# Gate product in seven block products, with weight sums on GpSimd and float16 mixes

## Chip, cores, metric

The kernel runs on the 8 cores of one Trainium2 chip. Each core computes 1024 of the 8192 rows of the output (2 sequences of 4096); all weights are read by every core, and nothing is exchanged between cores (a core that starts inside a sequence computes 128 rows ahead of its own to warm up the recurrence). The metric is the device time of the slowest core in microseconds (us). Engines: TensorE (PE in the profile), VectorE (DVE), ScalarE (ACT), GpSimd (POOL) and SyncE (SP), which here only issues DMAs.

## What is computed

```python
xn = layernorm(x)                                # rows of 2048
prev = xn shifted by one row
xk, xv, xr, xg = xn + (prev - xn) * tm_*         # four mixes, one vector each
r, k, v = xr @ Wr.T, xk @ Wk.T, xv @ Wv.T
g = sigmoid(xg @ Wg.T)                           # the gate product
attn = sigmoid(r) * wkv_scan(k, v)
o = (attn * g) @ Wo.T                            # the output product
s = layernorm(o) * ln_g + ln_b
f = silu(xn @ ternary(W).T * scale + bias)       # gated feed-forward
y = x + s * f
```

## The kernel before

Every product is cut into matmuls of a 128x128 stationary block and up to 512 moving columns that accumulate in one of eight PSUM banks; `mm` (L381) records each. Instructions of each engine run in the order in which the program writes them; `P.op` (L53) and `P.dma` (L72) put the waits of an instruction ahead of it in its engine's queue, so everything behind it on that engine waits too. Banks are taken in turn by `next_bank` (L200).

The stages stand one after the other on PE: r, then k and v by channel block with the recurrence on DVE, then the feed-forward product f (L811 to L862, four slabs of 512 output columns, 8 blocks of 128 rows each), the gate product (L924 to L948) and the output product (L989 to L1008).

The gate product: the mix xg lies transposed in `mova` (16 channel blocks of 128 partitions, bfloat16); `g_lerp` (L799) makes it on DVE by `lerp` (L327: a TENSOR_SCALAR at L331, then a SCALAR_TENSOR_TENSOR at L334), spread over the feed-forward stage by `lerp_at`. The weights come as eight units of 256 output channels in the slots of `gslot` (L803), loaded by Pool DMAs (`feed`, L377), which convert float32 to bfloat16. A unit is four tiles of 16 matmuls (2 output blocks by 2 halves of the rows). `g_evict` (L871) takes the sigmoid on ACT (L874) and multiplies it into `att` on DVE (L876).

The output product: for each block `tb` of 128 rows four slabs `s` of Wo, 16 matmuls each. `finish` (L957) makes statistics (L960), multiplies (o - mean) by the gain (L968), and adds the rest into `zt` (L974), which SP stores. Pool prepares each block ahead in `residual` (L913): for each slab `gate_rows` (L887) multiplies the feed-forward result `g2` with ln_b into `hx` (L891) and with ln_g in place (L893), and then `add_x` (L896) adds the rows of x with an accumulating DMA (L87). For blocks 0 and 1 this is done during the gate product with small row loads (`gate_early`, L900). `hx` has three buffers. `lng` and `lnb` are loaded by SP behind the last gate matmul (L953, L954).

Of the kernel before, what the change touches and what calls it, by code (L numbers as in the profile page):

```python
# [16 lines left out]
C = 2048  # L17
# [84 lines left out]
def build_nc():  # L102
# [23 lines left out]
    def at(name, shape, dtype, offset):  # L126
# [3 lines left out]
    mova = at("mova", [128, CH, T_ALL], BF16, A)  # L130
    movb = at("movb", [128, CH, T_ALL], BF16, B)
# [11 lines left out]
    lu = [at("lu0", [128, T_ALL], F16, SMALL), at("lu1", [128, T_ALL], F16, ROWS + 20736)]  # L143
    lq = [lu[0][:, 0:512], lu[0][:, 512:1024], lu[1][:, 0:512], lu[1][:, 512:1024]]
# [7 lines left out]
          for s in range(2)]  # L152
# [31 lines left out]
    bst = [sm("bst%d" % i, 24) for i in range(2)]  # L184
    mv = [sm("mv%d" % i, 2) for i in range(2)]
    sd = [sm("sd%d" % i, 1) for i in range(2)]
    rs = [sm("rs%d" % i, 1) for i in range(2)]
# [623 lines left out]
    lerp_at = {0: (), 1: range(4), 2: range(4, 7), 3: range(7, 16)}  # L811
    t_fend = {}
    for s in range(4):
# [4 lines left out]
        todo += [("l", ic) for ic in lerp_at[s]]  # L818
        if s < 2:
# [51 lines left out]
    def g_evict(b, och, h, tok):  # L871
        k = nsg[0] % 4
        nsg[0] += 1
        t = P.op("ACT", lambda e: e.activation(sg[k][:, :], ps[b][:, :], AF.Sigmoid), tok, sg_free[k])  # L874
        bank_free[b] = t
        sg_free[k] = P.op("DVE", lambda e: e.tensor_tensor(  # L876
            att[:, och, 512 * h:512 * h + 512], sg[k][:, :], att[:, och, 512 * h:512 * h + 512],
            OP.mult), t, t_att[och])
        t_fin[och] = sg_free[k]

    hx_free = [None, None, None]
    t_low = t_ga[15]
    lrow_free = [[t_low, t_low], [t_low, t_low]]
# [3 lines left out]
    def gate_rows(tb, s, gain, offset, *tokens):  # L887

        g = g2[s][:, tb, :]
        dst = hx[tb % 3][:, 512 * s:512 * s + 512]  # L890
        t = P.op("POOL", lambda e: e.tensor_tensor(dst, g, offset, OP.mult),  # L891
                 t_g2[(s, tb)], hx_free[tb % 3], *tokens)
        t_gain[(tb, s)] = P.op("POOL", lambda e: e.tensor_tensor(g, g, gain, OP.mult), t)  # L893
        return t

    def add_x(tb, *tokens):  # L896
        t_hx[tb] = P.dma("POOL", "hx%d" % (tb % 3), hx[tb % 3][:, :],
                         x_d[129 + 128 * tb:257 + 128 * tb, :], *tokens, accum_op=OP.add)

    def gate_early(s):  # L900

        k = s % 2
        t = [P.dma("SP", "lrow%d_%d" % (k, j), lrow[k][j][:, :],
                   rows_d[j:j + 1, 512 * s:512 * s + 512].to_broadcast([128, 512]),
                   lrow_free[k][j], t_f3)
             for j in range(2)]
# [188 lines left out]
```

How the kernel before makes its waits and increments, by code:

```python
        def run(e):  # L60
            for s, n in todo:
                e.wait_ge(s, n)
            if drain:
                e.drain()
            ins = emit(e)
            if signal:
                ins.then_inc(self.sem[eng], 1)
# [13 lines left out]
        def run(e):  # L81
            for s, v in todo:
                e.wait_ge(s, v)
            if accum_op == OP.bypass:
                e.dma_start(out, in_).then_inc(sem, 16)
            else:
                e.dma_start(out, in_, accum_op=accum_op).then_inc(sem, 16)
# [7 lines left out]
        def run(e):  # L95
            for s, v in todo:
                e.wait_ge(s, v)
```

## Time and profile before

| what | us |
|---|---|
| device time, median of 3 runs | 742.28 (742.2 to 742.5) |
| span of the profiled execution, slowest core | 741.1 |
| PE busy | 708.5 (96%) |
| DVE busy | 467.7 (63%) |
| ACT busy | 241.2 (33%) |
| POOL busy | 123.6 (17%) |

The span runs from the first to the last instruction of a core; the device time has some 1 us around it. A busy PE is PE with matmuls in its pipeline: the 379 ns that the profile gives for a 512-column matmul overlap with the next one. "Idle before" in a group is the time for which its engine had nothing to do just ahead of the group's instructions, with what ended that. The other cores span 739.0 to 740.3 us.

### The profile page before, as it was taken

Reading aid. Unit: us, or ns where it says so; the run is one execution under the profiler, and the core shown is the slowest. Engines: PE = TensorE matmul, PEld = TensorE weight load, DVE = VectorE, ACT = ScalarE, POOL = GpSimd, SP = SyncE. Lnnn points to the kernel's source line nnn. Section 1 sums busy time; section 2 is a strip of 40 time slices with the busy share of each in tenths; the row PEclk is TensorE's granted clock in tenths of the full one; section 3 lists DMA queues with packets and bytes.
Section 4 is the critical chain, followed back from the end, with each engine's and each line's share of the span. In section 5 each row is a group of like instructions: output and inputs, shape, how many; then the busy total and the mean of one; then the engine's idle time right before and its main releaser. Section 6 shows DMA issues by size and latency. Waiting matters only on the chain.

```text
span 741.1 us, 10353 instructions; the slowest of 8 cores (739.0 to 741.1 us)
## 1 busy us (share of the span) xinstructions
PE 708.5 (96%) x3850; PEld 371.0 (50%) x3850; DVE 467.7 (63%) x580; ACT 241.2 (33%) x344; POOL 123.6 (17%) x156
## 2 busy tenths in 40 slices
PE   1799999999999999999999999999999999999994
PEld 1447644456666666666665444444444444444441
DVE  5877589957777677776789496584111210566565
ACT  3766751043444234441126654412111110000000
POOL 1000101001010010100000000112134410876710
PEclk9999999999999999999999999999999999999997
DMA  8996194444783957739316933993999875356643
GB/s 237 204 194 167 33 210 84 73 114 88 196 155 94 224 120 205 147 91 218 65 50 200 332 116 74 183 175 28 139 173 165 152 153 159 78 150 157 185 113 113
DMA packets 22372, 107.71 MB, mean 145 GB/s; under 512 B 2482, under 2 KB 2610, under 8 KB 14898
## 3 DMA queue, kind: packets, MB, share of 16 engines
q0 software_dynamic: 12672, 50.34, 40.8%
q1 hardware_dynamic: 9648, 56.71, 24.5%
q8 instruction: 31, 0.51, 0.3%
q14 instruction: 17, 0.14, 0.1%
q10 hardware_dynamic: 4, 0.02, 0.0%
HBM read 140.61 MB, written 8.39 MB: 201 GB/s over the span
## 4 chain that ended last, share of the span: by engine, by line
PE 83%; DVE 6%; DVEq 5%; issue 2%; ACT 2%; DMA 2%; SPq 0%; ACTq 0%
PE ps L382 82%; DVEq L64 5%; DVE movb L334 3%; DMA xs<-x 2%; ACT xh L270 1%; DVE bst L246 1%; DVE mova L349 1%; ACT lu L346 0%; PE ps L292 0%; DVE mova L334 0%; DVE zt L974 0%; DVE xn L319 0%; ACT raw L402 0%; DVE ps L968 0%; DVE nm L264 0%
## 5 line engine op out<-in xcount | busy, mean ns | idle before, releaser
L382 PE MATMUL ps<-mova,wR 128*128 128x384 bf16 (+2 forms) x1568 | 284.7, 340 | 1.6 <-DVE zb L645 0.5
L382 PEld LDWEIGHTS ps<-mova,wR 128*128 128x128 bf16 x1568 | 152.5, 98 | 127.9 <-issue 6.2
L382 PE MATMUL ps<-movb,wR 128*128 128x384 bf16 x768 | 127.4, 326 | 0.0
L382 PE MATMUL ps<-wo,att 128*128 128x512 bf16 x512 | 110.7, 379 | 0.0
L382 PE MATMUL ps<-wq,xn 128*128 128x512 bf16 x512 | 110.7, 379 | 0.0
L382 PEld LDWEIGHTS ps<-movb,wR 128*128 128x128 bf16 x768 | 75.2, 98 | 49.6
L382 PEld LDWEIGHTS ps<-wo,att 128*128 128x128 bf16 x512 | 50.1, 98 | 60.4
L382 PEld LDWEIGHTS ps<-wq,xn 128*128 128x128 f16 x512 | 50.0, 98 | 60.4 <-issue 0.3
L876 DVE TENSOR_TENSOR att<-sg,att 128x512 bf16<-128x512 bf16 x32 | 17.2, 536 | 94.1 <-ACT sg L874 94.1
L719 DVE TENSOR_TENSOR kv<-ps,ek 128x384 f32<-128x384 f32 x48 | 26.6, 557 | 51.4 <-PE ps L382 47.9
L960 DVE BATCH_NORM_STATS2 bst<-ps 128x6 f32<-128x512 f32 x32 | 21.4, 692 | 46.4 <-PE ps L382 46.4
L874 ACT ACTIVATE sg<-ps 128x512 bf16<-128x512 f32 x32 | 19.1, 597 | 87.3 <-PE ps L382 87.3
L334 DVE SCALAR_TENSOR_TENSOR mova<-xn,vec_sb,lu 128x1152 bf16<-128x1152 f16 (+2 forms) x33 | 44.0, 1333 | 3.1
L653 ACT ACTIVATE ek<-ps,hb 128x128 f32<-128x128 f32 x16 | 5.9, 367 | 120.3 <-PE ps L382 120.2
L382 PE MATMUL ps<-mova,wX 128*128 128x512 bf16 x192 | 44.9, 379 | 0.0
L665 DVE TENSOR_TENSOR_SCAN zb<-w_sb,ek 128x1152 f32<-128x1152 f32 x16 | 40.9, 2559 | 1.5
L680 DVE TENSOR_TENSOR_SCAN za<-w_sb,kv 128x1152 f32<-128x1152 f32 x16 | 40.9, 2558 | 1.5
L710 ACT ACTIVATE wq<-stg,nmag 128x2048 bf16<-128x2048 f32 x16 | 31.3, 1995 | 22.1 <-DVE stg L708 22.1
L784 DVE SCALAR_TENSOR_TENSOR ps<-ps,nscale,bias 128x512 f32<-128x512 f32 x32 | 24.2, 757 | 20.1 <-PE ps L382 18.8
L85 POOL DMA_DIRECT2D wR<-wv x16 | 8.5, 534 | 157.8 <-PE ps L382 157.8
L292 PE MATMUL ps<-vec_sb,xh 128*128 128x128 f16 (+1 forms) x160 | 13.0, 242 | 21.0 <-DMA vec_sb<-vec 16.3
L963 ACT ACTIVATE sd<-mv,eps 128x1 f32<-128x1 f32 x8 | 2.4, 294 | 93.4 <-DVE mv L962 93.4
(83 smaller groups left out, 642.6 us busy)
## 6 DMA issues: line engine op xcount, KB each, us to landing
stg<-wf SPq DMA_DIRECT2D x32, 1024.0 KB, 9.0
xs<-x SPq DMA_DIRECT2D x9, 1024.0 KB, 12.7
wR<-wk POOLq DMA_DIRECT2D x16, 512.0 KB, 11.3
wR<-wv POOLq DMA_DIRECT2D x16, 512.0 KB, 10.5
wo<-wo POOLq DMA_DIRECT2D x16, 512.0 KB, 23.4
y<-zt SPq DMA_DIRECT2D x7, 1024.0 KB, 7.2
wR<-wg POOLq DMA_DIRECT2D x12, 512.0 KB, 15.1
stg<-x POOLq DMA_DIRECT2D x6, 1024.0 KB, 9.5
```

The lines of the kernel that those rows point to most:

```text
L64: e.drain()
L292: t_tr[(b, h)] = P.op("PE", lambda e, ic=ic, c=c, view=view: e.transpose(view[:, n * c:n * c + n], xh[s][0:n, 128 * ic:128 * ic + 128], id ...
L334: return P.op("DVE", lambda e: e.scalar_tensor_tensor(dst, xn[:, ic, col - 1:col - 1 + n], vec[:, 16 * tm + ic:16 * tm + ic + 1], u[:, 0:n ...
L382: return P.op("PE", lambda e: e.matmul(bank, w_ap, m_ap, start=first, stop=last), *tokens, signal=signal)
L665: P.op("DVE", lambda e: e.tensor_tensor_scan(zb[:, 1:1 + T_ALL], wb, ek[m][:, :], 0.0, OP.mult, OP.add), t_weu, drain=True)
L680: P.op("DVE", lambda e: e.tensor_tensor_scan(za[:, 1:1 + T_ALL], wb, kv[:, :], 0.0, OP.mult, OP.add), drain=True)
L710: t_wq[(s, q)] = P.op("ACT", lambda e: e.activation(dst, stg[i][:, :], AF.Sign, bias=nmag[:, 0:1]), t, t_nmag, wq_free[s % 2], *tokens)
L719: bank_free[b] = P.op("DVE", lambda e, j=j, b=b: e.tensor_tensor(kv[:, 384 * j:384 * j + 384], ps[b][:, 0:384], ek[m][:, 384 * j:384 * j + ...
L784: t = P.op("DVE", lambda e: e.scalar_tensor_tensor(ps[b][:, :], ps[b][:, :], nscale[:, 0:1], bias[s % 2][:, :], OP.mult, OP.add), tok, t_b ...
L874: t = P.op("ACT", lambda e: e.activation(sg[k][:, :], ps[b][:, :], AF.Sigmoid), tok, sg_free[k])
L876: sg_free[k] = P.op("DVE", lambda e: e.tensor_tensor(att[:, och, 512 * h:512 * h + 512], sg[k][:, :], att[:, och, 512 * h:512 * h + 512], ...
L960: P.op("DVE", lambda e, s=s: e.bn_stats(bst[m][:, 6 * s:6 * s + 6], ps[banks[s]][:, :]), toks[s])
```

## The change

The gate product of each unit is done as a 2x2 by 2x2 block product with seven block products (Strassen's, in Winograd's arrangement) in place of eight. Blocks of the weights: two halves of the 2048 input channels by two output blocks; blocks of the mix: the same halves of the channels by two halves of the rows. A block product is 8 matmuls of 512 columns.

- The mixes `mova` and `movb` and the gate mix `gm` are float16.
- `g_tokens` makes four differences of mix blocks on DVE (8 x 512 elements each), three of them between the evictions of the last feed-forward slab and the fourth behind that stage.
- `g_weights` makes four sums of weight blocks for each unit on Pool, into one of two buffers `gs` and one in place. Those of unit 0 are written behind the last eviction of the feed-forward stage, those of unit u+1 behind product 3 of unit u-1.
- On PE a unit is products 1, 2, 6, 5, 7, 4, 3; 4 and 3 run inside the next unit. Intermediate sums are copied from PSUM by ACT (`g_keep`) and added by DVE (`g_add`), then sigmoid and multiply as before.
- Slabs 0 and 3 of Wo are loaded during the gate product, slab 2 behind product 7 of the last unit, half of slab 1 behind the gate product. The output product begins with slabs 0 and 3 of blocks 0 to 3; the results are copied to SBUF by ACT (`hold`), and slabs 2 and 1 follow. The first two of these (block 0) run between the last products of unit 7.
- `gate_early` is gone: Pool prepares all eight blocks behind the gate product.

```diff
+    def g_tokens(k):
+        lo, hi = slice(0, 8), slice(8, 16)
+        one, two = slice(0, 512), slice(512, 1024)
+        if k == 3:
+            dst, p, q, w = gt[3][:, :, :], gm[:, hi, two], gm[:, lo, two], t_fend[(2, 7)]
+        elif k == 1:
+            dst, p, q, w = gm[:, lo, two], gm[:, lo, two], gm[:, lo, one], None
+        elif k == 2:
+            dst, p, q, w = gt[2][:, :, :], gm[:, hi, two], gm[:, lo, two], t_fend[(2, 7)]
+        else:
+            dst, p, q, w = gt[4][:, :, :], gm[:, hi, one], gt[2][:, :, :], t_f3
+        t_gt[k] = P.op("DVE", lambda e: e.tensor_tensor(dst, p, q, OP.subtract), w, drain=True)
+
+    def g_weights(u):
+        w = unit[gslot[u]]
+        s = gs[u % 2]
+        lo, hi = slice(0, 8), slice(8, 16)
+        one, two = slice(0, 128), slice(128, 256)
+        ready = (have[("wg", u, 0)], have[("wg", u, 1)])
+        P.op("POOL", lambda e: e.tensor_tensor(s[:, 1, :, :], w[:, lo, one], w[:, lo, two], OP.subtract),
+             *ready, gs_free[u % 2], t_gt[2], t_f3 if u else None)
+        P.op("POOL", lambda e: e.tensor_tensor(w[:, lo, two], w[:, lo, two], w[:, hi, two], OP.add),
+             drain=True)
+        P.op("POOL", lambda e: e.tensor_tensor(s[:, 0, :, :], w[:, lo, two], w[:, lo, one], OP.subtract),
+             drain=True)
+        t_gs[u] = P.op("POOL", lambda e: e.tensor_tensor(s[:, 2, :, :], w[:, hi, one], s[:, 0, :, :],
+                                                        OP.subtract), drain=True)
...
-    lerp_at = {0: (), 1: range(4), 2: range(4, 7), 3: range(7, 16)}
+    lerp_at = {0: (), 1: range(5), 2: range(5, 12), 3: range(12, 16)}
...
+        if s == 3:
+            todo += [("t", 3), ("t", 1), ("t", 2), ("w", 0)]
...
+    g_tokens(4)
+    feed("wg", 3, "R1")
+    feed("wg", 4, "R2")
...
+        elif k == 6:
+            gp[(u, 6)] = g_part(a, lambda i: s[:, 0, i, :], lambda i: gt[2][:, i, :], False,
+                                t_x[(u, 0)], t_gs[u], t_gt[2])
...
+            gp[(u, 3)] = g_part(c, lambda i: s[:, 2, i, :], lambda i: gm[:, 8 + i, 512:1024], False,
+                                t_add[(u, 2)])
+            gs_free[u % 2] = gp[(u, 3)]
...
+    for u in range(8):
+        gb[u] = [next_bank() for _ in range(3)]
+        g_mm(u, 1)
+        g_mm(u, 2)
+        g_keep(u, 0, 1)
...
+        if u:
+            g_mm(u - 1, 4)
+            g_end(u - 1)
+        if u in (1, 2, 3):
+            feed("wg", u + 4, gslot[u + 4])
+        if u == 3:
+            for q in range(4):
+                feed_wo(0, q, t_f3)
...
+        g_mm(u, 6)
+        g_keep(u, 1, 6)
+        if u:
+            g_mm(u - 1, 3)
+            g_last(u - 1)
+        if u < 7:
+            g_weights(u + 1)
+        g_mm(u, 5)
+        g_mm(u, 7)
+        g_keep(u, 2, 7)
+        g_add(u, 2, gb[u][2], 5, inside=True)
...
+    for q in range(4):
+        feed_wo(2, q, gp[(7, 7)])
+    o_part(0, 0, range(15))
+    g_mm(7, 4)
+    g_end(7)
+    o_part(0, 3, range(15))
+    g_mm(7, 3)
+    g_last(7)
+    t_gend = gp[(7, 3)]
...
+    residual(0)
+    residual(1)
+    residual(2)
+    for s in (0, 3):
+        o_part(0, s, range(15, 16))
+        hold(0, s)
+        o_stats(0, s)
+    for tb in range(1, 4):
+        for s in (0, 3):
+            o_part(tb, s, range(16))
+            hold(tb, s)
+            o_stats(tb, s)
+    for pair in ((0, 1), (2,), (3,)):
+        for s in (2, 1):
+            for tb in pair:
+                o_part(tb, s, range(16))
+                o_stats(tb, s)
+                if s == 1:
+                    finish(tb)
+                    residual(tb + 3)
```

## Rows read from the trace of the kernel before

**Rows 1.** Busy time by stage: stretch, length, engines with instructions, clock, DMA, GB/s.

```profile
399.60:510.10 110.50, 110.50 (x513) 50.09 (x512) 76.94 (x85) 50.11 (x49) 5.28 (x10) 1.00 0.67 167
510.10:620.60 110.50, 110.50 (x514) 50.10 (x512) 17.48 (x32) 20.39 (x33) 32.17 (x40) 1.00 0.88 143
620.60:731.10 110.50, 110.50 (x513) 49.90 (x510) 61.04 (x102) 3.94 (x9) 59.97 (x54) 1.00 0.51 143
```

**Rows 2.** The chain that ended last: start us, us, what.

```profile
368.31 362.83 PE ps L382 x1728
...
735.26 0.75 DVE zt L974
```

**Rows 3.** Timeline where the gate product begins, and one gate sigmoid.

```profile
509.94 13.98 PE L382 MATMUL ps<-mova,wR 128*128 128x512 bf16 x64
...
555.15 0.60 ACT L874 ACTIVATE sg<-ps 128x512 bf16<-128x512 f32 x1 [2.86 <-PE ps L382]
```

**Rows 4.** Pool's gain products: groups by line and shape, 480 to 741 us.

```profile
L893 POOL TENSOR_TENSOR g<-g,lng 128x512 bf16<-128x512 bf16 x24 | 27.8, 1160 | 3.8 <-POOL stg L891 0.5
...
L891 POOL TENSOR_TENSOR stg<-g,lnb 128x512 f32<-128x512 bf16 x16 | 18.6, 1162 | 10.4 <-DVE zt L974 10.4
```

**Rows 5.** Timeline of Pool, the first block prepared in the output stage.

```profile
629.87 1.16 POOL L891 TENSOR_TENSOR hx<-g,lnb 128x512 f32<-128x512 bf16 x1 [21.45 <-DMA lnb<-rows]
631.17 1.16 POOL L893 TENSOR_TENSOR g<-g,lng 128x512 bf16<-128x512 bf16 x1
...
639.55 0.89 POOL L87 DMA_DIRECT2D hx<-x  x1
```

**Rows 6.** Timelines of DVE and Pool where gate multiplies meet gain products.

```profile
549.01 0.42 DVE L876 TENSOR_TENSOR att<-sg,att 128x512 bf16<-128x512 bf16 x1 [3.10 <-ACT sg L874]
555.92 0.94 DVE L876 TENSOR_TENSOR att<-sg,att 128x512 bf16<-128x512 bf16 x1 [2.78 <-ACT sg L874]
...
555.42 1.16 POOL L893 TENSOR_TENSOR g<-g,lrow 128x512 bf16<-128x512 bf16 x1
556.54 1.35 POOL L891 TENSOR_TENSOR stg<-g,lrow 128x512 f32<-128x512 bf16 x1
...
583.55 2.10 DVE L876 TENSOR_TENSOR att<-sg,att 128x512 bf16<-128x512 bf16 x1 [3.10 <-ACT sg L874]
...
583.89 1.47 POOL L891 TENSOR_TENSOR stg<-g,lrow 128x512 f32<-128x512 bf16 x1
```

**Rows 7.** Timeline of DVE in the last two feed-forward slabs.

```profile
474.11 1.29 DVE L708 TENSOR_SCALAR stg<-stg,inv 128x2048 f32<-128x2048 f32 x1 [3.89 <-DMA stg<-wf]
...
502.95 0.75 DVE L784 SCALAR_TENSOR_TENSOR ps<-ps,nscale,bias 128x512 f32<-128x512 f32 x1
503.61 0.48 DVE L331 TENSOR_SCALAR lu<-xn,om 128x1024 f16<-128x1024 f16 x1
504.18 1.28 DVE L334 SCALAR_TENSOR_TENSOR mova<-xn,vec_sb,lu 128x1024 bf16<-128x1024 f16 x1
505.38 0.75 DVE L784 SCALAR_TENSOR_TENSOR ps<-ps,nscale,bias 128x512 f32<-128x512 f32 x1
506.76 0.76 DVE L784 SCALAR_TENSOR_TENSOR ps<-ps,nscale,bias 128x512 f32<-128x512 f32 x1 [0.63 <-PE ps L382]
```

**Rows 8.** Timeline of Pool: DMA issues.

```profile
510.65 2.13 POOL L85 DMA_DIRECT2D wR<-wg  x4 [25.51 <-PE ps L382]
```

**Rows 9.** Two stretches behind the last matmul (columns as in rows 1); the first long matmuls.

```profile
732.00:734.00 2.00, 0.00 (x0) 0.00 (x0) 1.89 (x4) 0.29 (x1) 0.00 (x0) 0.80 0.00 0
734.00:736.00 2.00, 0.00 (x0) 0.00 (x0) 1.91 (x5) 0.00 (x0) 0.00 (x0) 0.50 0.00 0
...
25.20 1.06 PE L382 MATMUL ps<-xn,vec_sb 128*128 128x512 f16 x2
```

**Rows 10.** SP's issue of lng; DMA issues by name: KB each, median us to landing.

```profile
620.69 0.33 SPq L85 DMA_DIRECT2D lng<-rows  x1
...
wo<-wo POOLq DMA_DIRECT2D x16, 512.0 KB, 23.4
...
stg<-x POOLq DMA_DIRECT2D x6, 1024.0 KB, 9.5
```

More of the change, by code:

```diff
@@ L183, in build_nc @@
     ones = sm("ones", 128)
[L184 to L187, printed above, removed]
+    bst = [sm("bst%d" % i, 24) for i in range(4)]
+    mv = [sm("mv%d" % i, 2) for i in range(4)]
+    sd = [sm("sd%d" % i, 1) for i in range(4)]
+    rs = [sm("rs%d" % i, 1) for i in range(4)]
     nm = [sm("nm%d" % i, 1) for i in range(2)]
@@ L882, in build_nc, with g_gate, g_part @@
-    t_low = t_ga[15]
-    lrow_free = [[t_low, t_low], [t_low, t_low]]
+        return k, P.op("ACT", lambda e: e.activation(sg[k][:, :], src, AF.Sigmoid), *tokens, sg_free[k])
+    def g_gate(och, h, k, tok):
+        dst = att[:, och, 512 * h:512 * h + 512]
+        sg_free[k] = P.op("DVE", lambda e: e.tensor_tensor(dst, sg[k][:, :], dst, OP.mult),
+                          tok, t_att[och])
+        t_fin[(och, h)] = sg_free[k]
+    def g_part(bank, w_of, m_of, first, *tokens):
+        for i in range(8):
+            tok = mm(ps[bank][:, :], w_of(i), m_of(i), first and i == 0, i == 7,
+                     *(tokens if i == 0 else ()), signal=i == 7, chained=not first)
+        return tok
@@ new lines, in g_keep, with g_add @@
+    def g_keep(u, j, k):
+        x = gx[u % 2][j]
+        a = gb[u][0]
+        t_x[(u, j)] = P.op("ACT", lambda e: e.activation(x[:, :], ps[a][:, :], AF.Copy),
+                           gp[(u, k)], gx_free[u % 2][j])
+    def g_add(u, j, bank, k, inside=False):
+        x = gx[u % 2][j]
+        dst = x if inside else ps[bank]
+        t_add[(u, j)] = P.op("DVE", lambda e: e.tensor_tensor(dst[:, :], ps[bank][:, :], x[:, :], OP.add),
+                             gp[(u, k)], t_x[(u, j)])
+        if not inside:
+            gx_free[u % 2][j] = t_add[(u, j)]
@@ L884, in build_nc @@
+    for q in range(4):
[7 more added lines that the diff above has]
+    t_gend = gp[(7, 3)]
+    t_gall = t_fin[(14, 1)]
+    for q in range(2, 4):
+        feed_wo(1, q, t_gend)
+    hx_free = [t_gend] * 3
     t_hx = {}
     t_gain = {}
[L887 to L894, printed above, removed]
@@ L949, in build_nc @@
-    t_gend = tok
-    hx_free[2] = t_gend
+            g = g2[s][:, tb, :]
+            t = P.op("POOL", lambda e, g=g, c=c: e.tensor_tensor(h[:, c], g, lnb[:, c], OP.mult),
+                     t_g2[(s, tb)], hx_free[tb % 3], t_lnb)
+            t_gain[(tb, s)] = P.op("POOL", lambda e, g=g, c=c: e.tensor_tensor(g, g, lng[:, c], OP.mult),
+                                   t_lng, t)
+        t_hx[tb] = P.dma("POOL", "hx%d" % (tb % 3), h[:, :],
+                         x_d[129 + 128 * tb:257 + 128 * tb, :], t_gain[(tb, 3)], accum_op=OP.add)
@@ L953, in build_nc @@
+    t_lnb = P.dma("SP", "lnb", lnb[:, :], rows_d[1:2, :].to_broadcast([128, C]), t_gend)
     t_lng = P.dma("SP", "lng", lng[:, :], rows_d[0:1, :].to_broadcast([128, C]), t_gend)
-    t_lnb = P.dma("SP", "lnb", lnb[:, :], rows_d[1:2, :].to_broadcast([128, C]), t_gend)
     z_free = [t_gend, t_gend]
-    def finish(tb, banks, toks):
-        m = tb % 2
-        for s in range(4):
-            P.op("DVE", lambda e, s=s: e.bn_stats(bst[m][:, 6 * s:6 * s + 6], ps[banks[s]][:, :]),
-                 toks[s])
+    held = {}
@@ new lines, in build_nc, with hold, o_stats @@
+    t_held = {}
+    def hold(tb, s):
+        i = len(held)
+        held[(tb, s)] = oraw[i]
+        b = first[(tb, s)]
+        bank_free[b] = t_held[(tb, s)] = P.op(
+            "ACT", lambda e: e.activation(oraw[i][:, :], ps[b][:, :], AF.Copy), t_o[(tb, s)], t_gall)
+    def o_stats(tb, s):
+        m = tb % 4
+        if (tb, s) in held:
+            src, tok = held[(tb, s)], t_held[(tb, s)]
+        else:
+            src, tok = ps[first[(tb, s)]], t_o[(tb, s)]
+        P.op("DVE", lambda e: e.bn_stats(bst[m][:, 6 * s:6 * s + 6], src[:, :]), tok)
@@ L1009, in build_nc @@
+    for tb in range(4, NTB):
+        for s in range(4):
+            o_part(tb, s, range(16))
+            o_stats(tb, s)
+        finish(tb)
+        if tb + 3 < NTB:
+            residual(tb + 3)
     P.wait("SP", z_free[0], z_free[1])
```

212 lines of the change are left out of this document (111 added, 101 removed).

## The prediction, made before the changed kernel ran

> **What bounds the kernel now.** I read first the busy time by stage [rows 1]. The three windows are the gated feed-forward product, the gate product and the output product, 110.5 us each, and in each PE is busy for all of it at full granted clock, while DVE, ACT and Pool are busy for 4 to 77 us. The chain that ended last says the same [rows 2]: PE alone from 368.31 to 731.14, then 10 us of DVE and the last stores. So here the time is the number of matmuls. The gate and output products are 1024 matmuls of 512 columns between 509.94 [rows 3] and 731.14: 0.216 us each, 16 of them 3.46 us. The profiled execution spans 741.1 us and the median of the runs is 742.28, so 1.2 us lie around the span; I add differences to 742.28.
>
> **What is removed.** The gate product goes from 512 to 448 matmuls: 64 x 0.216 = 13.8 us off the path, if PE never waits. A unit is now 7 products of 8 matmuls, 12.1 us. float16 in place of bfloat16 has the same width, and the feed-forward matmuls that mix both types already run at this pitch; I cost it at nothing. The copies, adds and sigmoids of a unit are some 7 ACT operations of 0.60 us [rows 3] and 7 DVE operations of less than an eviction's 0.76 us [rows 7] in 12.1 us: hidden, and each has at least 3.46 us of other products before PE wants it.
>
> **What is added on Pool.** Each unit needs four weight sums on Pool, 1024 elements each, bfloat16 from bfloat16. The trace has no such operation. The nearest rows are Pool's gain products, 512 elements, one bfloat16 input and one float32, in 1.16 us with bfloat16 output and 1.16 us with float32 output [rows 4]. Bounds: 1.16 us, if 16-bit elements went through at double rate, and 2.32 us, if only their number counts. I take 2.28, near the upper end, because halving the output's width changes nothing in these rows. Two Pool operations of which one waits for the other lie 0.14 us apart [rows 5], so a unit's sums take D = 4 x 2.28 + 3 x 0.14 = 9.5 us (5.1 at the lower bound).
>
> The Trainium skill's page "GPSIMD Engine Reference" (section 3.1, elementwise cycle accounting) has 4497 ns for 2048 elements with two float32 inputs, and its section 4.1 would leave such sums to VectorE. By that figure 1024 elements would take 2.25 us, an estimate from that page, and the sum below would be 749.6; no run here shows the two-input operation at that size.
>
> **The wait at the start.** The sums of unit 0 wait for t_gt[2], the third of the three token differences that DVE makes at the end of the feed-forward stage, 4096 float16 elements each. The nearest row is the gate multiply, 512 elements of 16 bits in 0.42 us [rows 6]: at most 8 x 0.42 = 3.4; if it has the fixed 0.2 us that separates the 1.28 us of a 1024-element mix [rows 7] from 1.05 ns an element, 1.9. I take 2.4. DVE evicts the seventh tile at 506.76 to 507.43 [rows 7] and then makes that difference: done at 509.9 at the earliest. Before it DVE has 7 more mixes to place than had been left there, behind a quantization that waits for its DMA until 474.11 [rows 7]; adding up evictions (0.67), mixes (1.77) and differences from 475.4 gives 510.8. I take 510.4. Pool starts at 510.5, and products 1 and 2 of unit 0 end at 509.9 + 3.46 = 513.4; product 6 waits for the sums.
>
> During the sums DVE makes the fourth difference, some 2.3 us with two SBUF inputs. Rows show such a DVE operation and Pool exclude each other: the gate multiply takes 0.42 us alone, 0.94 when a Pool product runs (it ends 0.28 us after that), and 2.10 in the worst case; the Pool products beside them grow from 1.16 to 1.35 and 1.47 [rows 6]. So Pool loses 2.2 us here (0 if they interleave). The sums end at 510.5 + 9.5 + 2.2 = 522.2, and PE stands for 8.9 us.
>
> **The wait in each unit.** There are two weight buffers, but the sums of unit u+1 wait for product 3 of unit u-1, which PE does in unit u *behind* product 6 of unit u, and product 6 of unit u waits for the sums of unit u. So nothing is buffered ahead: from sums to product 6 and 3 (16 matmuls, 3.46 us) to the next sums. The period is D + 3.46 + some 0.4 us for the matmul's end and two handovers, and 0.3 for the gate multiplies that come between: 13.7 us against 12.1. Decisive is whether the sums fit in 40 of a unit's 56 matmuls, 8.6 us. The two weight loads and the slab loads on Pool's queue lie ahead of the sums, at 0.53 us an issue [rows 8]; they fall into the 3.46 us in which Pool waits anyway, even the six of unit 3 (3.2 us).
>
> Unit 1: four issues (2.1), sums 9.8, so product 6 of unit 1 may start at 534.2; PE is there at 522.3 + 48 x 0.216 = 532.7 and waits 1.5 us. Units 2 to 7 wait 6 x 1.6 = 9.4. All waits: 8.9 + 1.5 + 9.4 = 19.8 us, against 13.8 saved: **the gate comes out 6.0 us longer.** Bounds: without any exclusion, and the operation at 2.2 us, about 1 us shorter; with 0.3 us lost at each of four gate multiplies and the differences at their upper price, about 14 longer. In this working the total of the waits is 8 D - 56, so the gate breaks even at an operation of 2.1 us.
>
> **TensorE's clock.** After the last matmul at 731.14 the granted clock is 0.80 in 732 to 734 and 0.50 in 734 to 736 [rows 9]: it falls to 1.2 GHz about 2 us into an idle stretch. After 8.9 us of waiting PE probably resumes at 1.2 GHz, at about twice 0.216 us a matmul (the first two 512-column matmuls of the kernel take 1.06 us [rows 9]); some eight of them would cost 1.7 us, of which 1.5 fall into unit 1's wait, so I add nothing. Waits of 1.6 us stay shorter than that fall.
>
> **The output product.** The first two blocks' gain products were made on Pool during the gate product and now lie behind its end, with the other six. With lnb and lng 9.2 us after the gate's end (620.69 to 629.87 [rows 5, 10]) and about 1 us for slab loads issued beside them, Pool makes eight blocks of 10.57 us (629.87 to the end of the DMA issue at 640.44 [rows 5]): 94.6 us after the gate's end. The kept tiles of blocks 0 to 3 add 16 DVE operations of 0.75 us with two SBUF inputs; no row of before shows one of that kind beside Pool, so 0 to 0.75 us each, and 0.4 taken from the rows above: 6.4. The last x lands 9.5 us later [rows 10], at 110.5; the last DVE pass wants it 4.1 us (735.26 - 731.14 [rows 2]) behind PE's end, at 104.1 + 4.1 = 108.2. So **2.3 us** at the end (0 to 8). The slabs come in time: slab 2 is issued 10 us before the gate's end and wanted 21 us behind it, 31 us against a median of 23.4 to landing [rows 10].
>
> The same page of the Trainium skill (section 8) says that GPSIMD shares its SBUF interfaces with VectorE, with contention where a DVE instruction has two SBUF inputs. The trace agrees for the gate multiply (0.42 to 0.94 and 2.10 us); by that rule the kept tiles exclude Pool for all of their 0.75 us, and the output stage would cost 7.9 us in place of 2.3 (rival 2).
>
> **Sum.** 742.3 - 13.8 + 19.8 + 2.3 = **750.6**.
>
> **Rivals.** (1) *Pool passes 16-bit elements faster.* At 1.16 us a unit's sums take 5.1 and fit; only the start wait remains: 510.5 + 5.1 + 2.2 - 513.4 = 4.4. Then 742.3 - 13.8 + 4.4, plus 0 to 2.3 at the end: 733 to 735, faster. For it: the inputs here are both 16-bit, in no row so far. Against: the output's width makes no difference. It decides at about 2.0 us an operation. (2) *Pool is the bound of the output stage too.* With 0.75 us lost at each kept tile, 16 x 0.35 = 5.6 us come on top of the 2.3: 756, and up to 759 if lnb comes 3 us later beside the slab loads. For it: Pool has no pause in that stage; against: a DVE operation that arrives between two Pool products costs Pool little. (3) *The sums take 9.2 us and nothing excludes them.* Start wait 6.3, 1.0 in unit 1, six times 1.0: 13.3, the saving is just eaten, 742 to 744.
>
> **How the numbers follow.** The forecast, 745 to 755, has 0.46; rival 2 has 0.18, rival 3 0.12 (two thirds of it within the bound), rival 1 with whatever else lets the sums fit 0.24. The range goes from 734 to 759. 0.2% of this kernel, 1.5 us, is what a measurement can tell from no change. Faster 0.27, within 0.08, slower 0.65.
>
> **What would show it.** Right: Pool's sums at about 2.3 us each; one PE wait of 7 to 10 us some 3.5 us into the gate product and a lower clock behind it; then a PE wait before product 6 of each unit, released by Pool, with units 13.5 to 14 us apart. In the output stage Pool without a break and the last zt waiting for hx. Wrong: sums near 1.2 us, units at 12.1 us, PE at full busy from about 518 on; or a PE wait released by ACT or DVE.

## The result, and the profile after

| | before | after |
|---|---|---|
| device time, median, us | 742.28 | 800.6 (797.4 to 801.0) |
| ratio, 95% interval | | 1.0773 (1.0753 to 1.0793) |
| span of the profiled execution, slowest core, us | 741.1 | 799.4 |
| PE busy, us | 708.5 (96%) | 709.7 (89%) |
| POOL busy, us | 123.6 (17%) | 196.2 (25%) |

The forecast was 750.6 us with a range from 734 to 759: the sign was right, the size was not. Executions in which a die was disturbed are left out of all medians here; e3 and e10 are an exception, and their paragraphs say why.

Busy time by stage after (columns as in [rows 1]): the feed-forward stage, the gate product with the 30 output matmuls inside it, the rest of the output product.

```profile
399.50:508.80 109.30, 109.30 (x508) 49.52 (x507) 82.19 (x88) 49.09 (x49) 4.09 (x6) 1.00 0.57 150
508.80:672.50 163.70, 114.34 (x480) 48.59 (x479) 49.46 (x57) 34.10 (x57) 80.62 (x56) 0.84 0.41 71
672.50:789.40 116.90, 107.63 (x483) 47.58 (x481) 68.23 (x103) 8.61 (x17) 85.27 (x74) 0.97 0.70 165
```

PE began the gate product at 508.8, 1.1 us earlier than before. The second stretch has 163.7 us; 6.5 of them are the 30 output matmuls, so the gate product takes 157.2 us against 110.5 [rows 1]: 46.7 us longer, where 6.0 were forecast. The output product (6.5 + 116.9) takes 123.4 us, 12.7 more than before (110.7, from 620.44 to PE's end at 731.14); 2.3 were forecast. 742.3 - 1.1 + 46.7 + 12.7 = 800.6.

Of the 157.2 us, 448 matmuls at 0.216 us are 96.8. Waiting makes 49.4. Of the other 11.0 some 10 are matmuls at a lower clock behind four of the waits, and the rest is the end of the last matmul ahead of each wait (0.16 us each). These are all the waits of PE in the gate product, on its timeline:

```profile
523.01 3.57 PE L391 MATMUL ps<-gt,gs 128*128 128x512 f16 x8 [10.56 <-POOL gs L845]
...
546.48 3.57 PE L391 MATMUL ps<-gt,gs 128*128 128x512 f16 x8 [10.35 <-POOL gs L845]
...
562.40 1.89 PE L391 MATMUL ps<-gt,gs 128*128 128x512 f16 x8 [0.85 <-POOL gs L845]
...
578.00 1.89 PE L391 MATMUL ps<-gt,gs 128*128 128x512 f16 x8 [3.35 <-POOL gs L845]
...
608.07 3.57 PE L391 MATMUL ps<-gt,gs 128*128 128x512 f16 x8 [17.82 <-POOL gs L845]
...
623.87 1.89 PE L391 MATMUL ps<-gt,gs 128*128 128x512 f16 x8 [0.81 <-POOL gs L845]
...
639.18 1.89 PE L391 MATMUL ps<-gt,gs 128*128 128x512 f16 x8 [3.06 <-POOL gs L845]
...
653.98 2.98 PE L391 MATMUL ps<-gt,gs 128*128 128x512 f16 x8 [2.56 <-POOL gs L845]
```

Each stands ahead of product 6 and is released by Pool's last sum, as the forecast had it. But eight equal units wait from 0.81 to 17.82 us. Pool's timeline says why:

```profile
522.70 2.17 POOL L85 DMA_DIRECT2D wR<-wg  x4
524.86 2.16 POOL L839 TENSOR_TENSOR gs<-wS 128x1024 bf16<-128x1024 bf16 x1
539.67 2.12 POOL L841 TENSOR_TENSOR wS<-wS 128x1024 bf16<-128x1024 bf16 x1 [12.65 <-issue]
541.95 2.12 POOL L843 TENSOR_TENSOR gs<-wS 128x1024 bf16<-128x1024 bf16 x1 [0.16 <-issue]
544.22 2.12 POOL L845 TENSOR_TENSOR gs<-wS,gs 128x1024 bf16<-128x1024 bf16 x1 [0.16 <-issue]
...
578.89 2.13 POOL L85 DMA_DIRECT2D wo<-wo  x4
581.77 2.12 POOL L839 TENSOR_TENSOR gs<-wR 128x1024 bf16<-128x1024 bf16 x1 [0.74 <-PE ps L391]
601.26 2.11 POOL L841 TENSOR_TENSOR wR<-wR 128x1024 bf16<-128x1024 bf16 x1 [17.37 <-issue]
```

A sum takes 2.12 us (2.28 were forecast from [rows 4]). The second, third and fourth sum of a unit have a drain ahead of them; the third and fourth follow after 0.16 us, but ahead of the second, the first that drains, Pool stands for 4.59, 12.65, 0.37, 2.90, 17.37, 0.34, 2.58 and 2.04 us in units 0 to 7, and for no instruction that the profile shows ("issue"). Where it is long, Pool had just issued weight or slab loads; unit 0 is the exception. The longest is behind six loads. The last of them, a wo issued at 580.45, landed 20.4 us later, at 600.88, and Pool goes on at 601.26:

```profile
DMA to landing us min/median/max: 20.4/20.4/20.4
```

In the output stage the loads of lnb and lng and the first products of Pool:

```profile
684.82 1.16 POOL L1082 TENSOR_TENSOR hx<-g,lnb 128x512 f32<-128x512 bf16 x1 [10.56 <-DMA lnb<-rows]
690.25 1.17 POOL L1084 TENSOR_TENSOR g<-g,lng 128x512 bf16<-128x512 bf16 x1 [4.27 <-DMA lng<-rows]
```

Pool's second product begins 17.7 us behind the gate product's end; the forecast had about 10. PE then waits for blocks that are not finished (`zt`), in the middle of the stage and not at its end:

```profile
737.10 7.07 PE L391 MATMUL ps<-wo,att 128*128 128x512 bf16 x32 [1.85 <-DVE zt L1127]
747.53 8.37 PE L391 MATMUL ps<-wo,att 128*128 128x512 bf16 x32 [3.36 <-DVE zt L1127]
759.95 29.47 PE L391 MATMUL ps<-wo,att 128*128 128x512 bf16 x128 [4.06 <-DVE zt L1127]
```

That is 9.3 us of waiting; most of the other 3.4 us is slower matmuls (8.37 us for 32 where the row above has 7.07).

### The profile page after: what moved, and what is told of

Its sections match the earlier page's. It is cut to its first block, busy times and chain, and to the rows that moved or that the text cites. A ratio compares the mean times of both kernels' runs of the same rounds, so it can differ in the third digit from the quotient of the medians.

```text
span 799.4 us, 10399 instructions; the slowest of 8 cores (786.0 to 799.4 us)
## 1 busy us (share of the span) xinstructions
PE 709.7 (89%) x3786; PEld 367.7 (46%) x3786; DVE 513.1 (64%) x608; ACT 259.5 (32%) x376; POOL 196.2 (25%) x188
## 4 chain that ended last, share of the span: by engine, by line
PE 52%; issue 9%; POOL 9%; DVEq 7%; DVE 7%; DMA 7%; POOLq 6%; ACT 2%; SPq 0%; ACTq 0%
PE ps L391 52%; DVEq L64 7%; POOLq L64 6%; POOL g L1084 3%; DVE movb L343 3%; DMA lng<-rows 2%; POOL gs L845 2%; DMA xs<-x 2%; POOL stg L1082 2%; DMA stg<-x 1%; DMA stg<-wf 1%; POOL hx L1082 1%; DVE mova L358 0%; DVE bst L255 0%; DVE gt L826 0%
## 5 line engine op out<-in xcount | busy, mean ns | idle before, releaser
L391 PE MATMUL ps<-mova,wR 128*128 128x384 f16 (+2 forms) x1184 | 201.0, 327 | 1.1 <-DVE zb L654 0.5
L391 PEld LDWEIGHTS ps<-mova,wR 128*128 128x128 bf16 x1184 | 115.5, 98 | 81.3 <-issue 3.9
L391 PE MATMUL ps<-movb,wR 128*128 128x384 f16 x768 | 127.4, 326 | 0.0
L391 PE MATMUL ps<-wq,xn 128*128 128x512 bf16 x512 | 110.7, 379 | 0.0
L391 PE MATMUL ps<-gt,gs 128*128 128x512 f16 x128 | 36.4, 435 | 49.4 <-POOL gs L845 49.4
L986 DVE TENSOR_TENSOR ps<-ps,gx 128x512 f32<-128x512 f32 x16 | 11.1, 695 | 63.5 <-PE ps L391 63.5
L930 DVE TENSOR_TENSOR att<-sg,att 128x512 bf16<-128x512 bf16 x32 | 29.6, 933 | 25.7 <-ACT sg L926 25.7
L391 PEld LDWEIGHTS ps<-gt,gs 128*128 128x128 bf16 x128 | 13.1, 107 | 69.6 <-issue 58.9
L391 PE MATMUL ps<-mova,wX 128*128 128x512 f16 x192 | 44.9, 379 | 0.0
L1084 POOL TENSOR_TENSOR g<-g,lng 128x512 bf16<-128x512 bf16 x32 | 40.6, 1270 | 8.7 <-DMA lng<-rows 4.3
L979 ACT ACTIVATE gx<-ps 128x512 f32<-128x512 f32 x24 | 14.2, 592 | 81.4 <-PE ps L391 81.4
## 6 DMA issues: line engine op xcount, KB each, us to landing
xs<-x SPq DMA_DIRECT2D x9, 1024.0 KB, 12.8
```

The costliest lines, as they stand in the source:

```text
L930: sg_free[k] = P.op("DVE", lambda e: e.tensor_tensor(dst, sg[k][:, :], dst, OP.mult), tok, t_att[och])
L1084: t_gain[(tb, s)] = P.op("POOL", lambda e, g=g, c=c: e.tensor_tensor(g, g, lng[:, c], OP.mult), t_lng, t)
```

## The experiments

Theory A for the gate product: a drain on Pool waits until the DMAs that Pool has issued have landed. Its rivals stand in the expectations.

**e1: waits in place of drains.**

```diff
-        P.op("POOL", lambda e: e.tensor_tensor(w[:, lo, two], w[:, lo, two], w[:, hi, two], OP.add),
-             drain=True)
+        t = P.op("POOL", lambda e: e.tensor_tensor(w[:, lo, two], w[:, lo, two], w[:, hi, two], OP.add), t)
```

and so for the other two.

> The changed kernel with one edit: the three drains inside a unit's weight sums on Pool become waits on the sum before (Pool's own semaphore). Theory A: the drain on Pool holds the next sum until the DMAs issued from Pool ahead of it have landed. Then the gaps behind the first sum of a unit (4.6, 12.7, 0.4, 2.9, 17.4, 0.3, 2.6, 2.0 us on the profiled core) shrink to about 0.16 us each, a unit's sums take 9.0 us, PE's waits for the sums go from 49 us to 14 to 18, and the time is 756 to 764. Theory B: Pool is still writing descriptors for the queued DMAs in these gaps (or DVE holds the shared port), and the drain has no part in it: the gaps stay, 795 to 801.

772.2 us (770.7 to 773.4), ratio 1.0393 (1.0374 to 1.0413). The gaps are gone, behind the same loads:

```profile
520.81 2.17 POOL L85 DMA_DIRECT2D wR<-wg  x4
522.96 2.16 POOL L839 TENSOR_TENSOR gs<-wS 128x1024 bf16<-128x1024 bf16 x1
525.27 2.12 POOL L841 TENSOR_TENSOR wS<-wS 128x1024 bf16<-128x1024 bf16 x1
527.53 2.12 POOL L842 TENSOR_TENSOR gs<-wS 128x1024 bf16<-128x1024 bf16 x1
```

So the gaps came out as A says; the time did not (756 to 764 were expected). It is set by pairs of cores whose granted clock goes to 0.81 behind the start wait. This is core 3 of the profiled execution, and then core 5, whose clock stayed at 1.00 (columns as in [rows 1]):

```profile
550.00:600.00 50.00, 50.00 (x192) 20.71 (x191) 14.64 (x23) 13.63 (x23) 33.93 (x25) 0.81 0.73 118
```

```profile
550.00:600.00 50.00, 47.69 (x220) 21.06 (x219) 20.66 (x28) 15.80 (x27) 39.20 (x29) 1.00 0.76 122
```

192 matmuls in 50 us against 220. Core 3 spans 769.2 us, core 5 752.2; all cores at full clock lie between 750 and 756 in four executions. The slowest of them in each execution span 754.7 to 756.2 us; the slowest cores after span 795.9 to 799.4. So without the clock of 0.81 the drains would be worth 40 to 45 us. On core 5 PE waits 7.50 us at the start and then 0.57 to 0.88 us in each of units 2 to 7, where it had waited up to 17.82.

**e2: the drain alone, in the kernel before.** A drain ahead of each gain product by ln_g, nothing else:

```diff
-        t_gain[(tb, s)] = P.op("POOL", lambda e: e.tensor_tensor(g, g, gain, OP.mult), t)
+        t_gain[(tb, s)] = P.op("POOL", lambda e: e.tensor_tensor(g, g, gain, OP.mult), t, drain=True)
```

> The kernel before, with a drain put ahead of each gain product by ln_g on Pool (the one that follows the product by ln_b), nothing else. It measures the drain by itself. Theory A: the first drains, at about 539 us with up to 14 weight and slab DMAs issued from Pool since 510 still on their way, wait 10 to 35 us, and those where nothing is under way cost at most 0.2 us; the time stays within 742 to 744, since nobody waits for Pool there. Theory B: every drained product starts 0.1 to 0.3 us behind the one before it, wherever the DMAs are.

761.25 us (one execution) against 742.7. Pool's timeline:

```profile
524.49 2.14 POOL L85 DMA_DIRECT2D wo<-wo  x4
537.00 1.16 POOL L891 TENSOR_TENSOR stg<-g,lrow 128x512 f32<-128x512 bf16 x1 [10.36 <-PE ps L382]
571.04 1.16 POOL L893 TENSOR_TENSOR g<-g,lrow 128x512 bf16<-128x512 bf16 x1 [32.88 <-issue]
572.15 1.40 POOL L891 TENSOR_TENSOR stg<-g,lrow 128x512 f32<-128x512 bf16 x1
573.76 1.16 POOL L893 TENSOR_TENSOR g<-g,lrow 128x512 bf16<-128x512 bf16 x1 [0.21 <-POOL stg L891]
```

The same instruction waits 32.88 us where loads are under way and 0.21 us where none are. The last load ahead of it, issued at 526.05, took 41.9 us to land, until 567.96; the drain ends at 571.04, 3.1 us later. Three more such drains stood 13.41, 6.51 and 6.20 us, each behind DMAs issued just before, and ended 0.2 us behind the landing of the last of them. So a drain makes such waits without the change, too. That the time would stay was wrong: Pool, held by the drains, issued a weight load late, and PE waited 13.52 us for it.

**e3: e1 with product 3 ahead of product 6** (`g_mm(u - 1, 3)` and `g_last(u - 1)` written ahead of `g_mm(u, 6)`), so that a weight buffer comes free one product earlier.

> The semaphore version (e1) with one more edit: on PE, product 3 of unit u-1 comes before product 6 of unit u. Theory (the weight buffer is not a buffer: the next sums wait for a product that PE does behind the product that waits for these sums): units 2 to 7 come 12.1 us apart instead of about 13.1, the waits of about 1 us in each of them vanish, and the time falls by 5 to 8 us against e1. Rival (Pool's own rate, with DVE's exclusions, is the limit): the units stay 13 us apart and the time within 2 us of e1.

771.8 us over all six executions. This time says nothing of the edit, since in five of them pairs of cores were at 0.81 again; the sixth took 752.5 us. Cores at full clock span 744.7 to 751.3 us, some 5 us less than those of e1.

**e4: e1 with unit 0's sums early**, as soon as their loads are there and the recurrence is over:

```diff
-             *ready, gs_free[u % 2], t_gt[2], t_f3 if u else None)
+             *ready, gs_free[u % 2], t_gt[2] if u else t_att[15], t_f3 if u else None)
...
             for u in range(3):
                 feed("wg", u, gslot[u])
+                if u == 0:
+                    g_weights(0)
```

> The semaphore version (e1) with one more edit: the sums of unit 0 stand directly behind its weight load in Pool's queue and wait for the end of the recurrence instead of the third token difference. Theory: PE's wait at the start of the gate product (10.6 us in the changed kernel, some 7 to 8 expected in e1) vanishes, and with it the stretch at the lower clock: 8 to 11 us less than e1. Rival (the token differences are as late as the sums, so that product 6 waits for DVE instead): at most 3 us less than e1.

749.5 us (749.1 to 750.6), ratio 1.0091 (1.0075 to 1.0107): 22.7 less than e1, where 8 to 11 were expected, because in these executions no core went to 0.81 behind the start; against the full-clock cores of e1 it is some 7. PE's longest wait at the start, and the first two of six in the units, which lie 12.83 us apart:

```profile
519.11 2.78 PE L391 MATMUL ps<-gt,gs 128*128 128x512 f16 x8 [2.81 <-ACT gx L979]
540.53 1.89 PE L391 MATMUL ps<-gt,gs 128*128 128x512 f16 x8 [0.58 <-POOL gs L843]
553.36 1.89 PE L391 MATMUL ps<-gt,gs 128*128 128x512 f16 x8 [0.58 <-POOL gs L843]
```

**e5: all weight sums on DVE**, drains and all (DVE issues no DMAs in this kernel).

```diff
-        P.op("POOL", lambda e: e.tensor_tensor(s[:, 1, :, :], w[:, lo, one], w[:, lo, two], OP.subtract),
-             *ready, gs_free[u % 2], t_gt[2], t_f3 if u else None)
+        P.op("DVE", lambda e: e.tensor_tensor(s[:, 1, :, :], w[:, lo, one], w[:, lo, two], OP.subtract),
+             *ready, gs_free[u % 2], t_f3 if u else None)
```

> The changed kernel with the four weight sums of every unit on DVE in place of Pool (those of unit 0 ahead of the last mixes), nothing else. Theory (Pool's sums, their drains and their place in Pool's queue are all that stretches the gate product): 1024 elements of 16 bits take 0.7 to 0.8 us on DVE, no PE wait above 2 us is left between 509 and 610, the gate product takes 97 to 101 us, and the output stage still ends late because Pool prepares its blocks as before: 741 to 747. Rival (seven products of 8 matmuls with copies and adds between them can't be fed by ACT and DVE in order): PE waits for ACT or DVE in each unit, 750 or more.

746.2 us (744.5 to 748.5), ratio 1.0049 (1.0028 to 1.0071). PE waits 3.3 us at the start (no more than 2 were expected) and 8.8 us in the output stage; the later gate units wait for nothing. A sum takes 0.69 us on DVE, and the next one, with its drain, follows 0.1 us behind it. The time is still above that of before: the 13.8 us saved go into those waits, the slow matmuls behind them and a longer end behind PE's last matmul.

**e6: e1 with both edits of e3 and e4.**

> Sums still on Pool, with semaphores in place of drains, unit 0's sums early (as in e4), and product 3 of unit u-1 ahead of product 6 of unit u on PE (as in e3). Theory of the buffer that is no buffer: the waits of 0.58 us in each unit of e4 and the 2.8 us in unit 1 shrink to nothing, units 12.1 us apart, 3 to 7 us less than e4 (743 to 747). Rival (Pool's rate is the limit): units stay 12.8 us apart, within 1 us of e4.

745.7 us (744.8 to 751.8), ratio 1.0057 (1.0022 to 1.0092): 3.7 less than e4, and the waits of 0.58 us are gone. The 2.8 us of the start were expected to go too, but 0.53 and 2.64 us are left there; in the output stage PE waits 1.81, 3.63 and 2.16 us for `zt`.

**e7: e6 with lnb and lng loaded behind product 7 of unit 7**, into places that are free by then, and slab 2 behind the gate product in their stead:

```diff
+    t_lnb = P.dma("SP", "lnb", lnb[:, :], rows_d[1:2, :].to_broadcast([128, C]), gp[(7, 7)])
+    t_lng = P.dma("SP", "lng", lng[:, :], rows_d[0:1, :].to_broadcast([128, C]), gp[(7, 7)])
-    for q in range(4):
-        feed_wo(2, q, gp[(7, 7)])
     o_part(0, 0, range(15))
...
     t_gall = t_fin[(14, 1)]
+    for q in range(4):
+        feed_wo(2, q, t_gend)
```

> e6 with one more edit: lnb and lng are loaded behind product 7 of the last unit, where the changed kernel loads slab 2 of Wo, and slab 2 is loaded behind the gate product, where they were. Theory of the output stage (Pool's preparation of eight blocks, begun only when both rows have landed 12 to 17 us behind the gate, sets the end): Pool begins 10 to 17 us sooner, the three PE waits for zt (9 us in the changed kernel) vanish, 7 to 12 us less than e6. Rival (Pool's 12 us a block and the x transfers are the limit, wherever they begin): at most 3 us less, PE still waiting for zt. Rival (slab 2 is late now): PE waits for wo.

733.2 us (733.0 to 734.1), ratio 0.9876 (0.9855 to 0.9897): 12.5 less than e6, and faster than the kernel before. Pool's second product begins 5.3 us behind the gate product's end, where it had been 17.7. Of the three waits of the output stage one is left, the last row here; the first two rows are the waits at the start:

```profile
513.42 1.89 PE L391 MATMUL ps<-gt,gs 128*128 128x512 f16 x8 [0.99 <-ACT gx L979]
...
519.20 3.27 PE L391 MATMUL ps<-gt,gs 128*128 128x512 f16 x8 [2.16 <-ACT gx L979]
...
693.88 27.79 PE L391 MATMUL ps<-wo,att 128*128 128x512 bf16 x128 [0.16 <-DVE zt L1127]
```

**e8: e5 with that edit of e7.**

> e5 (sums on DVE) with the edit of e7 (rows loaded first, slab 2 behind the gate). If both theories hold, what is left of the plan is the whole saving of 64 matmuls less 1 to 3 us of small waits: 729 to 734. If the output stage is bound by Pool all the same: 740 to 745.

733.25 us (733.2 to 733.7), ratio 0.9873 (0.9858 to 0.9889). With the drains gone from Pool, Pool and DVE carry the sums equally well.

**e9: e7 with the three drains back.**

> The kernel of e7_rows (733.2 us) with the three drains put back into the weight sums; nothing else differs. Theory A (a drain on Pool waits until the DMAs that Pool has issued have landed): at each unit whose sums stand behind weight or slab loads the first drain waits 8 to 24 us, PE waits for the sums (more than 20 us in all, released by the second or third sum), and the time is 25 to 45 us more than that of e7_rows, 758 to 778. Rival B (the drain's price came from the order of products 6 and 3 or from the late sums of unit 0, both mended here): gaps of 0.1 to 0.4 us ahead of each sum, no PE wait above 3 us, 732 to 736.

772.7 us (771.1 to 774.3), ratio 1.041 (1.0389 to 1.0431): the drains alone cost 39.4 us here. The place where six loads precede the sums, on Pool and then on PE:

```profile
569.96 2.17 POOL L839 TENSOR_TENSOR gs<-wR 128x1024 bf16<-128x1024 bf16 x1
590.16 2.12 POOL L841 TENSOR_TENSOR wR<-wR 128x1024 bf16<-128x1024 bf16 x1 [18.02 <-issue]
```

```profile
596.97 3.57 PE L391 MATMUL ps<-gt,gs 128*128 128x512 f16 x8 [16.30 <-POOL gs L845]
```

The last of these loads landed at 589.78. In each of units 1 to 7 the first drain stands 4.56 to 18.02 us (8 to 24 were expected) and ends 0.2 to 0.5 us behind the landing of the last DMA that Pool had issued. The same holds in the profile after, in the six units in which one was still under way (0.2 to 0.5 us). That is what speaks for the landing, and against a drain that waits for some other work on these transfers.

**e10: e7 with unit 0's sums late again**, as the change has them (the edit of e4 undone).

> The kernel of e7_rows with the sums of unit 0 back behind the last token difference but one (as the change has them). Theory A (only the wait itself): PE stands 7 to 8 us ahead of product 6 of unit 0 in place of 1 to 2, slow matmuls behind it, then everything as in e7_rows: 738 to 744. Theory C (a wait of that length on all cores at once is followed by some 150 us in which some cores get a granted clock near 0.81): cores of which the granted clock is about 0.81 from 530 to 690 us, their gate units 14 to 15 us in place of 12.1, and those cores 15 to 30 us longer than the others: 750 to 770.

767.7 us (766.9 to 768.9) over all five executions. PE stands 7.50 to 9.44 us at the start on the eight cores. Both theories are seen at once: in each execution two to six cores, always whole pairs of 0-1, 2-3, 4-5 and 6-7, span 763 to 767 us (theory C), and the others 735 to 740, the slowest of them 738.1 to 739.6, which with the 1.2 us around the span is theory A's time. A core at full clock (core 3) and one at 0.81 (core 5), the same stretch:

```profile
550.00:600.00 50.00, 50.00 (x234) 22.68 (x232) 24.34 (x29) 16.85 (x30) 41.70 (x30) 1.00 0.77 127
```

```profile
550.00:600.00 50.00, 50.00 (x192) 20.72 (x191) 18.55 (x24) 13.65 (x24) 36.05 (x26) 0.81 0.71 118
```

**e11: e7 with the first gate sigmoid behind the copy of product 6**, so that its table load (1.28 us) is no longer in front of that copy on ACT.

```diff
-        k, t = g_sigmoid(ps[b][:, :], t_add[(u, 0)])
-        bank_free[b] = t
-        g_gate(2 * u, 0, k, t)
+        if u:
+            k, t = g_sigmoid(ps[b][:, :], t_add[(u, 0)])
...
         g_keep(u, 1, 6)
+        if u == 0:
+            k, t = g_sigmoid(ps[b][:, :], t_add[(u, 0)])
```

> The kernel of e7_rows with the first gate sigmoid (product 2 of unit 0, and the table load of 1.28 us in front of it) written behind the copy of product 6 in place of ahead of it. If the wait of 2.16 us ahead of product 7, released by ACT, is the table load and sigmoid in front of that copy, it falls to about 0.3 and the time by 1 to 2.5 us against e7_rows: 731 to 732.3. If PE's slow matmuls behind the first wait set it, or the table load then delays the next copy as much: within 0.6 us of e7_rows.

729.8 us (729.0 to 730.4), ratio 0.9831 (0.9818 to 0.9844), 3.4 less than e7, more than expected: the first wait fell from 0.99 to 0.28 us, the second wait fell from 2.16 us to nothing, and the slow matmuls behind it (3.27 us for eight, above) went with it. PE's only wait in the gate and output products is 0.28 us, and the last three rows of its timeline run without one:

```profile
607.53 3.40 PE L391 MATMUL ps<-wo,att 128*128 128x512 bf16 x15
610.76 1.89 PE L391 MATMUL ps<-gm,gs 128*128 128x512 f16 x8
612.49 104.50 PE L391 MATMUL ps<-wo,att 128*128 128x512 bf16 x482
```

The two products take 508.89 to 716.99: 208.1 us, against 960 x 0.216 = 207.4, and against 221.2 before.

**e12: the kernel before with a pause of PE and nothing else.** The second gate tile waits for 21 DVE operations whose results nothing uses, to see whether a common pause is enough for the clock of 0.81.

```diff
+    for i in range(21):
+        t_pause = P.op("DVE", lambda e: e.tensor_scalar(
+            lu[0][:, 0:1024], mova[:, 0, 0:1024], om[:, 0:1], None, OP.mult), t_f3, drain=True)
...
+                                   t_pause if (u, oc, h) == (0, 0, 1) else None)
```

> The kernel before (512 gate matmuls, no weight sums, bfloat16), with nothing changed but a pause of TensorE: the second tile of the gate product waits for 21 VectorE operations of some 0.5 us that are written behind the last eviction of the feed-forward stage (they make values that nothing uses), about 8 us of waiting on every core at the same place as the change's wait for the sums of unit 0. Theory C (a common pause of that length at that place is enough for the lower granted clock behind it): cores, in pairs, with a granted clock near 0.81 from some 530 us on for more than 100 us, those cores 15 to 30 us longer than the rest, 765 to 780; the other cores at 748 to 751. Rival D (the lower clock needs what the change brings: float16 operands, Pool's sums, or its transfers): every core at 0.99 to 1.00 from 530 us on, and 750 to 753 in all, the pause plus some 1.7 us of slow matmuls.

755.2 us (754.5 to 755.5), ratio 1.0162 (1.0144 to 1.0181). Every core is at 1.00 from 530 us on, as rival D says:

```profile
521.95 12.95 PE L382 MATMUL ps<-mova,wR 128*128 128x512 bf16 x47 [9.77 <-DVE lu L925]
```

The pause was 9.77 us, longer than the 8 meant, and the time is 12.5 us above the 742.6 of before beside it: the 47 matmuls behind the pause take 12.95 us, 2.6 more than at full pitch (47 x 0.216, and 0.16 for the last one's end).

## Why the prediction was wrong, point by point

**What bounds the kernel, and the 13.8 us: right.** Once PE no longer waits, in e11, the two products take 13.1 us less than before. e7 and e11 are 9.4 and 12.4 us faster in all than the runs of before beside them.

**A Pool sum at 2.28 us: right, 2.12.** Rival 1 (1.16 us) falls. The estimate from the page "GPSIMD Engine Reference" of the Trainium skill (section 3.1), 2.25, agrees within 6%.

**"Two Pool operations of which one waits for the other lie 0.14 us apart": the step that failed.** The rows behind it [rows 5] show a wait for a semaphore; the diff has `drain=True`. With semaphores the gap is 0.14 to 0.16 us (e1), with a drain 0.16 to 0.37 us where Pool's loads have landed, or land just then, and up to 17.4 (32.9 in e2) where they are still under way. The prediction moved the loads past the sums at "0.53 us an issue" and hid them in 3.46 us; it priced what an issue takes on the queue, and not that the next drain waits for what was issued. e1 (40 to 45 us on the cores at full clock) and e9 (39.4) give the price; no term of the sum had it, nor any rival. The sign does not hang on the drain: without it, the slowest full-clock cores of e1 give 756 to 757 us (spans plus 1.2), slower than before and inside the forecast's range, though the output stage is later there than the forecast had it.

One part stays open. In unit 0 of the profile after Pool stands 4.59 us although its last load had landed at 489.19, 20 us ahead of the sums. DVE's fourth difference runs beside it, but that need not be the cause: in e9 the sums of unit 0 begin at 465 us, with none of the differences beside them and Pool's last load landed, and Pool stands 4.27 us. In e2, too, the first drain ended 3.1 us behind the last landing and the next three 0.2 us. So the first drain of Pool in each of these kernels costs 3 to 4.6 us more than the transfers account for; no run shows why.

**The wait at the start, 8.9: right.** It is 7.50 to 9.44 us on the cores of e1 and e10, without drains, and 10.56 with them. The difference was done at 509.2 and not at 510.4, and the fourth difference beside the sums took 1.9 us from Pool in e1 (a sum of 3.98 us in place of 2.12) and not 2.2.

**The wait in each unit: right mechanism, the term D too large.** D is 4 x 2.12 + 3 x 0.15 = 8.93 us in place of 9.5, and 8.93 + 3.46 + 0.4 = 12.8 is the period of e4 (12.83; forecast 13.7): 0.6 to 0.7 us a unit in place of 1.6. The break-even was put at an operation of 2.1 us: on core 5 of e1, with 2.12, the gate product takes 111.6 us against 110.5 before. e3's edit, one product earlier, takes the waits in the units away (e6).

**The clock at no cost: wrong.** In the profile after, four of the eight waits are followed by eight matmuls in 2.98 to 3.57 us in place of 1.89, and by eight more in 2.53 to 3.06. Behind the wait of 17.82 us the granted clock is 0.50, which is 1.2 GHz (columns as in [rows 1]):

```profile
608.10:611.40 3.30, 3.30 (x8) 1.10 (x9) 0.00 (x0) 0.00 (x0) 0.87 (x2) 0.50 0.56 98
```

The three waits above 10 us cost 2.7 to 2.9 us each in this way and the wait of 2.56 us 1.7, some 10 us in all; e12 has 2.6 for a wait of 9.8. The waits of 3.35 and 3.06 us cost nothing: the matmuls behind them run at 1.00. So a wait's length alone did not tell its price here. From [rows 9] the prediction had 1.7 us, for the first wait alone, and let it fall into the next. There were four, and their 10 us stand in the gate product beside the waits; how much the waits would have grown without them, no run separates.

**The output product, 2.3: too small, in two terms.** It was 12.7. The lock per kept tile was right: the kept tiles take 1.35 us on DVE beside 0.75 of the others, and Pool's products beside them 1.42 to 1.48 in place of 1.16, 0.3 us each, as in [rows 6] (0.4 were taken in the sum, 0.75 in rival 2). DVE in 700 to 735 us of the profile after:

```profile
L1121 DVE SCALAR_TENSOR_TENSOR oraw<-oraw,mv,g 128x512 f32<-128x512 f32 x6 | 8.1, 1349 | 0.3
L1121 DVE SCALAR_TENSOR_TENSOR ps<-ps,mv,g 128x512 f32<-128x512 f32 x6 | 4.2, 747 | 0.0
```

This is what the page "GPSIMD Engine Reference" of the Trainium skill (section 8) says of DVE instructions with two SBUF inputs. The trace agrees, and it was not the bound. What was mis-sized is the landing of lnb and lng, 12 and 18 us behind the gate product's end beside six slab loads, for which the 9.2 us of [rows 5, 10] had been taken with about 1 us for those loads; and the place where a late block counts. The working looked at the last block only, but PE needs banks in the middle of the stage and waited there 9.3 us, with slow matmuls behind. e7, which loads lnb and lng early and slab 2 late, gives the price of the late rows: 12.5 us.

**The rivals.** Rival 3 (742 to 744) is near what the change would give with its waits shortened (e6, 745.7), rival 1's time (733 to 735) is that of e7, by another cause. None of them had the drain.

## What to carry to other kernels

Ask of each wait in a diff what it waits for: a drain on Pool waited here for the transfers that Pool had issued, while a wait on the operation before costs 0.16 us and is enough here. When small operations and loads share a queue, price the landing of the loads as well as their issue. And a tuned stream of matmuls can pay for a wait twice: here 2.6 to 2.9 us of slow matmuls follow each wait of more than 9 us in the profile after and in e12.

## What the runs showed of the hardware

- A drain on Pool ends only when the DMAs issued by Pool have landed: 12.65 and 17.37 us (after), 18.02 (e9), 32.88 (e2), against 0.16 to 0.34 us with none under way. It ends 0.2 to 0.5 us behind the last landing, except the first one of a kernel (3 to 4.6 us more). No such wait was seen on DVE, which issues none (0.1 us, e5).
- A granted clock of 0.81 for some 150 us (530 to 690) on pairs of cores, in 14 of 15 executions of e1, e3 and e10, the three kernels in which all cores stand 7.5 to 10.4 us at the start and then run on without long waits. In the executions counted here the pause alone does not bring it (e12), nor does the change's work without the pause (e4, e6, e7, e11). What it needs beside the pause is open. The page "TensorE: Matmul & The Clock Gate" of the Trainium skill (part 1) has a limit of 13/16 of the clock for a whole die once three of its cores run dense matmuls. The level agrees, and whole dies at it occur too: cores 4 to 7 in the profiled execution of e10, cores 0 to 3 at a mean of 0.817 in one of e4. But other executions of e10 hold a single pair while the die's other pair runs at full clock, and in the kernel before eight cores run dense matmuls at a mean granted clock of 0.99.
